# Adding the routed results of a mixture of experts to the batches by accumulating transfers

## The diff under test

The buffers `back` and all adds of GpSimd and VectorE on them are gone. GpSimd issues two transfers a batch instead, each of 256 KB from `res` with `accum_op=ALU.add` on the batch in `acc`: the first choice once the batch has its shared rows, the second once the first has landed. The first choices run two batches ahead. The rows of `res` are numbered otherwise, choice first, so that a transfer reads 2 KB in a run for each partition. SyncE stores a batch when its second transfer has landed.

```diff
--- before.py
+++ after.py
@@ -35,8 +35,6 @@
 OFF = [(0, 1), (0, 2), (0, 3), (2, 3), (1, 2), (1, 3)]
 LEAD = 7
 
-EARLY = 5
-
 
 def block_kernel(nc, x_in, w_up, w_down, attn_w, cols, rows, gate_w, b2rows, out):
     T = x_in.shape[0]
@@ -57,7 +55,8 @@
     disp = nc.dram_tensor("disp", [ROWS, ROW], F32, kind="Internal").ap()
     res = nc.dram_tensor("res", [DUMP + (NR + NS) * TOK, D], F32, kind="Internal").ap()
     wpack = nc.dram_tensor("wpack", [P, NE, W_ALL], F32, kind="Internal").ap()
-    res_b = res[0:DUMP].rearrange("(b c p k) d -> b p c k d", c=CH, p=P, k=TOP_K)
+
+    res_b = res[0:DUMP].rearrange("(k b p c) d -> k b p c d", c=CH, p=P, k=TOP_K)
 
 
     units = ([("s", n) for n in range(LEAD)] + [("t", j) for j in range(NT)] + [("s", n) for n in range(LEAD, NB)])
@@ -98,11 +97,9 @@
         ve, log_ve, seed = sb("ve", [P, 2, CH]), sb("log_ve", [P, 2, CH]), sb("seed", [P, 2, CH])
         newton, newton2 = sb("newton", [P, 2, CH]), sb("newton2", [P, 2, CH])
         rstd, shift = sb("rstd", [P, 2, CH]), sb("shift", [P, 2, CH])
-
         arena = sb("arena", [P, 8 * TOK])
         xn = arena[:, 0:TOK].rearrange("p (c d) -> p c d", d=D)
         xnT, q_exp, q_relu, qf, k_exp, k_relu, kf = [arena[:, i * TOK:(i + 1) * TOK] for i in range(1, 8)]
-        back = [arena[:, 2 * i * TOK:2 * (i + 1) * TOK].rearrange("p (c k d) -> p c k d", k=TOP_K, d=D) for i in range(4)]
         v1 = [sb(f"v1_{i}", [P, CH, D + 1]) for i in range(2)]
         a_diag, a_off = sb("a_diag", [P, CH, P]), sb("a_off", [P, 6, P])
         rden = sb("rden", [P, CH])
@@ -179,9 +176,8 @@
         ga_ready, glu_ready, lin_ready, act_ready = sem("ga_ready"), sem("glu_ready"), sem("lin_ready"), sem("act_ready")
         down_mm, biased, rows_done = sem("down_mm"), sem("biased"), sem("rows_done")
         scattered = [sem(f"scattered{i}") for i in range(3)]
-        back_in = [sem(f"back_in{i}") for i in range(4)]
-        summed, first_added, stored = sem("summed"), sem("first_added"), sem("stored")
-        early_out, late_out = sem("early_out"), sem("late_out")
+        added = [sem(f"added{n}") for n in range(NB)]
+        stored = sem("stored")
 
         def x_chunks(n):
             return acc[:, CH * n:CH * (n + 1)]
@@ -273,25 +269,8 @@
                 if j + 2 < NT:
                     tokens_in(j + 2)
 
-            def wait_out(n):
-                if n < EARLY:
-                    sp.wait_ge(early_out, n + 1)
-                else:
-                    sp.wait_ge(late_out, n - EARLY + 1)
-
-            def results_in(n):
-                if n >= 4:
-                    wait_out(n - 4)
-                sp.dma_start(back[n % 4][:], res_b[n]).then_inc(back_in[n % 4], 16)
-
-            for j in range(NT - 3, NT):
-                sp.wait_ge(scattered[j % 3], scattered_in(j))
-            for n in range(4):
-                results_in(n)
             for n in range(NB):
-                wait_out(n)
-                if n + 4 < NB:
-                    results_in(n + 4)
+                sp.wait_ge(added[n], 32)
                 sp.dma_start(out_b[n], x_chunks(n)).then_inc(stored, 16)
             sp.wait_ge(stored, 16 * NB)
 
@@ -651,14 +630,6 @@
                     dve.tensor_tensor(o_sb[i % 3][:], o_sb[i % 3][:], xg[i % 8][:, :, D + 1:].to_broadcast([P, CH, D]),
                                       ALU.mult).then_inc(rows_done, 1)
 
-            def add_choice(n, k):
-                if k == 0:
-                    dve.wait_ge(back_in[n % 4], 16 * (n // 4 + 1))
-                    dve.wait_ge(rows_done, unit_of_batch(n) + 1)
-                else:
-                    dve.wait_ge(first_added, n - EARLY + 1)
-                dve.tensor_tensor(x_chunks(n), x_chunks(n), back[n % 4][:, :, k], ALU.add).then_inc(late_out if k else first_added, 1)
-
             dve.wait_ge(c_loaded, 32)
             dve.tensor_copy(wide[:, 0], col[:, C_BV:C_BV + 1].to_broadcast([P, P]))
             dve.tensor_copy(wide[:, 1], col[:, C_SB2:C_SB2 + 1].to_broadcast([P, P])).then_inc(dve_const, 1)
@@ -726,9 +697,6 @@
                 activate(u)
             take_rows(NU - 2)
             take_rows(NU - 1)
-            for n in range(EARLY, NB):
-                add_choice(n, 0)
-                add_choice(n, 1)
 
         @block.gpsimd
         def _(pool):
@@ -744,9 +712,8 @@
                 b = n % 3
                 if n >= 3:
                     pool.wait_ge(sent[b], sent_in(n - 3))
-
-                pool.iota(ynb[b][:, :, :, D].bitcast(U32), pattern=[[1, TOP_K], [TOP_K * P, CH]], base=TOP_K * TOK * n,
-                          channel_multiplier=TOP_K).then_inc(id_done, 1)
+                pool.iota(ynb[b][:, :, :, D].bitcast(U32), pattern=[[T, TOP_K], [1, CH]], base=TOK * n,
+                          channel_multiplier=CH).then_inc(id_done, 1)
 
             def send(n, g):
 
@@ -767,14 +734,13 @@
                                             out_offset=bass.IndirectOffsetOnAxis(ap=xg[j % 8][:, c, D:D + 1].bitcast(U32), axis=0),
                                             in_=o_sb[j % 3][:, c], in_offset=None).then_inc(scattered[j % 3], 16)
 
-            def add_pair(n):
-                pool.wait_ge(back_in[n % 4], 16 * (n // 4 + 1))
-                pool.tensor_tensor(back[n % 4][:, :, 0], back[n % 4][:, :, 0], back[n % 4][:, :, 1], ALU.add).then_inc(summed, 1)
-
-            def add_routed(n):
-                pool.wait_ge(summed, n + 1)
-                pool.wait_ge(rows_done, unit_of_batch(n) + 1)
-                pool.tensor_tensor(x_chunks(n), x_chunks(n), back[n % 4][:, :, 0], ALU.add).then_inc(early_out, 1)
+            def add_choice(n, k):
+
+                if k == 0:
+                    pool.wait_ge(rows_done, unit_of_batch(n) + 1)
+                else:
+                    pool.wait_ge(added[n], 16)
+                pool.dma_start(x_chunks(n), res_b[k, n], accum_op=ALU.add).then_inc(added[n], 16)
 
             pool.affine_select(out=causal[:], in_=causal[:], compare_op=ALU.is_ge, fill=0.0, base=0,
                                pattern=[[1, P]], channel_multiplier=-1).then_inc(pool_const, 1)
@@ -826,9 +792,14 @@
                     send(n, g)
             for j in range(NT):
                 scatter(j)
-            for n in range(EARLY):
-                add_pair(n)
-                add_routed(n)
+            for j in range(NT - 3, NT):
+                pool.wait_ge(scattered[j % 3], scattered_in(j))
+            add_choice(0, 0)
+            add_choice(1, 0)
+            for n in range(NB):
+                if n + 2 < NB:
+                    add_choice(n + 2, 0)
+                add_choice(n, 1)
 
         @block.tensor
         def _(pe):
```

## What the kernel has to compute

```python
x = x + attention(layernorm(x), ...)
h = layernorm(x)                                  # xt below, [8192, 128]
scores  = softmax(xt @ gate_w.T)                  # 8 experts
idx     = top_k(scores + gate_b, 2)[1]            # two choices a token
weights = take_along_axis(scores, idx)
cw      = sum(one_hot(idx, 8) * weights[..., None], axis=1)
h1 = einsum('td,efd->etf', xt, w1) + b1[:, None]
h3 = einsum('td,efd->etf', xt, w3) + b3[:, None]
y  = einsum('etf,edf->etd', swiglu(h1 * h3), w2) + b2[:, None]
routed = einsum('te,etd->td', cw, y)
shared = swiglu((xt @ sw1.T + sb1) * (xt @ sw3.T + sb3)) @ sw2.T + sb2
return x + routed + shared
```

## Where the time went without the edit

| | before |
|---|---|
| time, median of 3 runs | 532.81 us (532.1 to 534.39) |
| the profiled execution | 529.21 us |
| its span on the core | 527.5 us |
| TensorE busy | 454.0 us (86%) |
| VectorE busy | 410.2 us (78%) |
| ScalarE busy | 272.3 us (52%) |
| GpSimd busy | 303.9 us (58%) |
| last scatter issued | 476.6 us |
| last shared rows added | 503.72 us |
| last routed result added | 524.0 us |

### Profiler output for the unedited kernel

The page is one execution under the profiler, slowest core; times in us unless marked ns, Lnnn a source line. Parts: engine busy times, 40 slices in busy tenths (PEclk is TensorE's granted clock), DMA queues, the critical chain, the costliest instruction groups (busy, mean ns, idle before and its releaser), DMA issues.

```text
span 527.5 us, 8037 instructions
## 1 busy us (share of the span) xinstructions
PE 454.0 (86%) x2178; PEld 291.3 (55%) x2178; DVE 410.2 (78%) x1331; ACT 272.3 (52%) x537; POOL 303.9 (58%) x333
## 2 busy tenths in 40 slices
PE   1799998999999897659999999999999999999910
PEld 1467776776777685335556555555555555545400
DVE  4356878888888774867779998987887879797975
ACT  3467777777777752513445555554545454433400
POOL 4000666666666767471027777777777777775600
PEclk9899999999999996979999999999999999999975
DMA  8950126222222222166115666655656565115969
GB/s 238 310 89 20 57 78 217 67 69 69 67 67 70 84 68 74 48 216 209 49 39 177 197 200 184 183 167 161 188 173 183 167 185 163 70 55 175 274 200 323
DMA packets 61630, 74.24 MB, mean 141 GB/s; under 512 B 8528, under 2 KB 43728, under 8 KB 61584
## 3 DMA queue, kind: packets, MB, share of 16 engines
q1 hardware_dynamic: 52496, 54.95, 36.3%
q0 software_dynamic: 9088, 18.76, 9.9%
HBM read 42.56 MB, written 30.42 MB: 138 GB/s over the span
## 4 chain that ended last, share of the span: by engine, by line
PE 45%; POOL 27%; issue 11%; DVE 10%; DMA 3%; ACT 3%; SPq 2%; DVEq 0%; ACTq 0%
POOL res L766 27%; PE bank L870 8%; PE bank L944 7%; PE bank L902 6%; PE bank L837 4%; PE bank L886 3%; PE bank L878 3%; PE bank L963 3%; PE bank L881 3%; PE bank L841 2%; PE bank L929 2%; PE bank L865 2%; ACT ynT L374 1%; DMA arena<-res 1%; DVE gate_act L617 1%
## 5 line engine op out<-in xcount | busy, mean ns | idle before, releaser
L766 POOL DMA_INDIRECT res<-o_sb,xg_all x156 | 156.8, 1005 | 80.5 <-issue 47.0
L760 POOL DMA_INDIRECT disp<-ynb,slot x128 | 124.4, 972 | 105.9 <-DVE slot L569 71.2
L944 PE MATMUL bank<-xT,wt 128*128 128x512 f32 x312 | 148.1, 598 | 6.7 <-DMA wt<-wpack 6.5
L944 PEld LDWEIGHTS bank<-xT,wt 128*128 128x128 f32 x312 | 53.2, 190 | 46.9 <-issue 35.4
L944 PE MATMUL bank<-ynT,shared_w 128*128 128x512 f32 x128 | 59.7, 605 | 0.9 <-DVE lin L626 0.9
L963 PEld LDWEIGHTS bank<-wt,act 128*128 128x128 f32 x312 | 41.0, 191 | 18.7 <-issue 17.4
L637 DVE SCALAR_TENSOR_TENSOR act<-lin,glu 128x512 f32<-128x512 f32 x55 | 41.0, 745 | 1.9
L648 DVE TENSOR_TENSOR o_sb<-bank,wt 128x512 f32<-128x512 f32 x39 | 26.8, 686 | 18.9 <-DMA res<-o_sb,xg_all 18.5
L963 PE MATMUL bank<-wt,act 128*128 128x128 f32 x312 | 41.1, 275 | 0.0
L404 ACT ACTIVATE glu<-gate_act 128x512 f32<-128x512 f32 x55 | 34.2, 622 | 10.3 <-DVE gate_act L620 10.3
L902 PE MATMUL bank<-arena 128*128 128x128 f32 (+2 forms) x224 | 38.8, 326 | 0.0
(11 more groups left out here) (151 smaller groups left out, 833.4 us busy)
## 6 DMA issues: line engine op xcount, KB each, us to landing
wt<-wpack SPq DMA_DIRECT2D x39, 386.0 KB, 3.4
xg_all<-disp SPq DMA_DIRECT2D x39, 260.0 KB, 2.9
arena<-res SPq DMA_DIRECT2D x16, 512.0 KB, 5.9
acc<-in_x SPq DMA_DIRECT2D x16, 256.0 KB, 5.4
ynb<-ynb SPq DMA_DIRECT2D x16, 256.0 KB, 2.6
out<-acc SPq DMA_DIRECT2D x16, 256.0 KB, 5.8
res<-o_sb,xg_all POOLq DMA_INDIRECT x156
wpack<-in_w_up SPq DMA_DIRECT2D x1, 2304.0 KB, 13.1
```

What stands on the lines that cost most here:

```text
L760: pool.indirect_dma_start(out=disp, out_offset=bass.IndirectOffsetOnAxis(ap=slot[:, n, k, c:c + 1], axis=0), in_=ynb[b][:, k, c], in_offse ...
L766: pool.indirect_dma_start(out=res, out_offset=bass.IndirectOffsetOnAxis(ap=xg[j % 8][:, c, D:D + 1].bitcast(U32), axis=0), in_=o_sb[j % 3] ...
L944: pe.matmul(bank[k][:], w[:, k * P:(k + 1) * P], x, start=True, stop=True).then_inc(up_mm, 1)
```

## On the chip

Change in run time: +2.2%.

The changed kernel takes 544.84 us, the median of five executions (542.0 to 553.07), against 532.81 us (532.1 to 537.08, five). The ratio is 1.0221, 95% interval 1.0174 to 1.0269: 12.0 us between the medians.

The account below looks back on a forecast made before the run. The prediction took the DMA engines to bound the tail; with span ends of 528 us from GpSimd's issue and near 538 from the engines, it put the time between, nearer the second: 538 us against 532.81, range 520 to 558.

Parts of the forecast that it names:

- The tail is bound by the DMA engines more than by any adding engine: From 478.95 us to the span's end at 527.5 us, 12.58 MB move, mostly at 350 to 380 GB/s.
- An accumulating 256 KB takes twice a plain one, 1.4 us: Tail transfers: a plain 256 KB takes 0.7 us at 370 GB/s, an accumulating one an estimated 1.4 us.
- A batch is 3.5 us of the engines, 16 are 56, and about 3 for the last landing: Tail: 2 x 1.4 + 0.7 = 3.5 us a batch, 56 us for 16, about 3 us for the last landing.
- the two sums: Two estimates of the tail's end: 528 us from GpSimd's issue, near 538 us from the DMA engines.
- the engines' sum: DMA engines in the tail: 56 us for 16 batches plus about 3 us; span ends near 538, ten and a half later.
- the issue sum: GpSimd's issue in the tail: 32 x 1.27 = 41 us plus some 8 us; 478.9 + 49 = 528, no change.
- Nothing that matters changes up to the last scatter: Before the tail: scatters keep number, size and engine, about 1.27 us apiece; only their destination rows are numbered otherwise.
- The gains named: Tail: the buffers, ten GpSimd adds, 22 VectorE adds, the transfer pause and 1.4 us per batch of VectorE go.
- the pause of 3.6 us: Tail before the change: transfers pause around 502.8 to 506.4 us, four buffers being full; the change removes this.
- The way to the other side: Tail: accumulation costs as a copy, issue well under 1 us; 34 us without a pause, kernel about 521 us.
- The direction: Whole kernel: slower 0.55, within 0.5% 0.17, faster by over 0.5% 0.28.

## Looking back

### Why the prediction had the direction and the mechanism right, and the size too small

The main cause: an accumulating transfer occupies the DMA engines twice as long as a copy of the same bytes, and the tail of this kernel, in which everything is read back and stored, is bound by those engines. By the packet records (the times that the packets took on their DMA engines, added up) the 8.39 MB of routed results took 47.3 us of the 16 engines as accumulating transfers and 23.5 us as plain copies issued by the same engine, in the same order and with the same waits; the kernel took 544.84 us with the one and 523.37 us with the other, and 532.81 us before the change.

- **"The tail is bound by the DMA engines more than by any adding engine": right.** VectorE was freed of 20 us of work and the last shared rows came 23.2 us behind the last scatter instead of 27.1, and none of it reached the end; behind those rows the engines still had 41 us to do.
- **"An accumulating 256 KB takes twice a plain one, 1.4 us": right, though only an estimate then.** With 16 of the 32 accumulating transfers left out the kernel took 22.1 us less, 1.38 us each. The Trainium skill, in "Collectives: The Full Stack", section "The bandwidth ceiling: the fold count and why AG ≠ RS ≠ AR", states that the reduce step of a ring of several ranks runs at half the rate of a copy because the addition needs two source reads, not because adding takes cycles. The factor here agrees, 47.3 to 23.5; that the second read is the reason is that page's account, and no run here takes it apart.
- **"A batch is 3.5 us of the engines, 16 are 56, and about 3 for the last landing": right in elapsed time, 2.7 us short in all.** Two transfers of 1.38 us and a store of 0.76 us (256 KB at the 344 GB/s that stores alone reached) are 3.52 us. This is an estimate from those runs. The stretch from the last scatter to the end took 64.0 us; the prediction's own terms make it 61.3: 2.3 to the first transfer, 56 and 3. The packet records add up to more, 63.5 us or 3.97 a batch, but they overlap: with stores alone their share was 1.15.
- **From the two sums to the forecast: the step that failed.** One sum, for GpSimd's issue, had no change (the span ends at 528 us); the other, for the engines, had the span end near 538, 10.5 us later. The forecast was to lie between the two, nearer the second. It was 538 us against 532.81, a rise of 5.2 us: half of what the engines' sum gives, where 12.0 us were measured. Either the issue sum was given half the weight, or the end of a span was set against a time that lies higher (the span of 527.5 us belongs to an execution of 529.21 us, and the median is 532.81); the text does not tell which. Neither holds. The engines' sum carried over whole, as a difference, is 532.8 + 10.5 = 543.3 us, 1.5 us under what was measured.
- **Why the issue sum deserved no weight.** Two limits on one stretch do not average; the longer one holds. Issuing took 28.7 us, 0.90 a transfer and not the 1.27 taken over from the scatters, and GpSimd's waits, 21.7 us, were for the full engines: with the first choices four batches ahead instead of two the transfers took 12.5 us to land instead of 7.6, and the kernel 547.0 us.
- **"Nothing that matters changes up to the last scatter": right in the time of the kernel, though not in the changed kernel's one profile.** There the last scatter came 10.6 us later than before. Of this, 4.0 us lie ahead of the first scatter (277.6 against 273.6 us), and 6.5 us are in the scatters' busy time. With the new row numbering alone in the kernel before the time was 532.6 us, ratio 1.0015 (0.9973 to 1.0058), and in the changed kernel with plain copies and in the one with the first choices alone the last scatter came at 477.6 and 478.1 us, against 476.6 before.
- **The gains named were real and smaller than the cost.** The packet records grew by 63.5 - 39.8 = 23.7 us, while the tail grew by 12.6 (61.2 against 48.6 us from its first transfer). The difference of 11 us is room that the tail of before had and the in-place transfers fill. It was more than the pause of 3.6 us that the prediction named: 12.58 MB at 370 GB/s are 34.0 us, and the transfers took 48.6. They did not move "mostly" at 350 to 380 GB/s either, but did so in fewer than half of the slices of that view, most of them behind the last unit.
- **The way to the other side, accumulation priced as a copy and 521 us: the right question.** With plain copies the kernel took 523.37 us. That the numbers lie so close is in part luck: the 34 us without a pause that were reckoned for the transfers were 40.7 in that kernel, and the prediction's sum from 478.9 us gives 513, with 8 us to 521 that it does not name.
- **The direction was no strong call.** Slower had a chance of 0.55, and a gain of over 0.5% one of 0.28.

### What to carry to other kernels

Ask which resource is full where the adds are before moving them into a transfer: where VectorE and GpSimd have time to spare and the DMA engines do not, an accumulating transfer gives away what is free and doubles what is scarce (47.3 against 23.5 us here). When a stretch has two limits, each with its sum, take the longer and not a mean, and carry the difference, not the end of the span, to the measured time. When an operation has no measured price, work the forecast out for each price it may have: a copy and twice a copy lay 21.5 us apart here.

### What the runs showed of the hardware

- The accumulating transfers from DRAM to SBUF ran in packets of 2,048 B at 176 ns in the median, the plain ones with the same access patterns and the same issuing engine in packets of 4,096 B at 159 ns, and plain reads issued by SyncE in packets of 2,048 B at 84 ns. Issuing the first choices four batches ahead instead of two left the rate at 206 GB/s.
- Direct transfers of 256 KB issued back to back by GpSimd followed each other in about 0.53 us as copies (two in 1.06 us) and in 0.88 to 0.90 us as accumulations (two in 1.76 us, twelve in 10.77); an indirect one of 128 rows took 0.97. The single durations in the views, 0.86 to 4.27 us in the kernel with the first choices alone, overlap and are no price.
- Reading runs of 2 KB instead of 1 KB brought little: 48.5 against 50.9 us from last scatter to end, and no difference in the kernel's time.
- While GpSimd added in the kernel before (483 to 497 us), five of VectorE's `TENSOR_SCALAR` operations took 0.72 to 1.43 us instead of the usual 0.43, 3.4 us more in all; in the changed kernel none took over 0.64. That is likely part of why its last shared rows come 3.9 us sooner behind the last scatter.
- The scatters' busy time went from 156.8 to 163.3 us over six profiles, and the traces show with what it goes. A scatter took up to 1.49 us instead of 0.97 when it began while VectorE was in an operation with both inputs in the SBUF (`act<-lin,glu` or `o_sb<-o_sb,xg_all`) or in a `TENSOR_SCALAR`. Of 936 scatters 137 took over 1.1 us, and every one of them began so; of the 627 that did not begin so, none did. The drawn-out ones lasted longer by what was left of VectorE's operation, less 0.13 us. Two lines of the changed kernel's timeline:

```profile
464.98 0.69 DVE L616 SCALAR_TENSOR_TENSOR act<-lin,glu 128x512 f32<-128x512 f32 x1
465.02 1.49 POOL L733 DMA_INDIRECT res<-o_sb,xg_all  x1 [0.30 <-issue]
```

The changed kernel's profile had 41 scatters drawn out by more than 0.03 us, 11.9 us in all, and that of before 26, 5.9 us in all. No run here moved the two engines against each other, so this is read from when they coincide, and not from an experiment.
